# Relational attention and top-2 experts on one core: blocks of 128 targets taken through norm, router and experts two at a time

## The chip, the cores and the metric

One core of one Trainium2 chip runs the whole program. The metric is the device time of one execution in microseconds. Times of an engine, of a wait or of a stretch come from one profiled execution.

## The reference, cut to what matters

3750 nodes of 256 features, 60000 edges sorted by target, 8 relations, 4 heads, 8 experts. Target `dst` is drawn as 3750·u², so low targets have many edges and high targets few.

```python
feat_all = einsum('ni,rhid->rnhd', layernorm(x), conv_weights)      # 8 relations x 256 columns a node
e     = leaky_relu(el[src] + er[dst], 0.2)                          # per edge and head
alpha = exp(e - segment_max(e, dst)) / segment_sum(exp(...), dst)
h     = segment_sum(alpha * feat_src, dst) + h_bias
x     = x + h
t     = layernorm(x)                                                # the tokens
probs = softmax(t @ router_w.T);  rw, re = top_k(probs, 2);  rw = rw / rw.sum()
out   = t + sum_e combine[:, e] * (gelu(t @ w1[e] + b1[e]) @ w2[e] + b2[e])
x     = x + out
```

All of it is float32.

## The kernel before

**Tiles.** The nodes are laid out in reverse order, so targets with few edges come first. 128 consecutive targets are a *window*; there are `NW` = 30. The edges are packed into 528 *slots* of 128, an even number for each window, at least two. 24 slots are a *chunk*: `NC` = 22 chunks. They go through a ring of three buffers of rows (`G_first`, `G_second`, `G_third`, `DEPTH` = 3).

**Stage one** (up to about 330 us): the layer norm, `x @ conv_w` for all relations into DRAM (`node_rows`), the sorting tables, the targets' logits. The change touches only the type of one table here (`brk`, `brkt`, `flag`).

**Stage two, chunk by chunk.** GpSimd (POOL) gathers the 24 slots of a chunk with 24 indirect DMAs, in two halves (`half`, L926 to L940); the first half of chunk c+3 waits until the first 12 slots of chunk c have been summed, the second half for the other 12 (`s_use`). VectorE (DVE) computes the logits of chunk c+1 (`logits`, L1272, which waits for that chunk's gathers), running maxima, carries, and weights, and multiplies 16 of 24 slots by their weights (`weigh`, L1341; ScalarE does the other 8, L1218). TensorE (PE) sums the slots into one PSUM row of targets, `psh`, by a product with a 0/1 matrix (L1118). A *cell* is the part of a window that lies in one chunk: PE opens it (L1009) and closes it (L1013), ScalarE copies it to `hacc` (L1153). At a chunk's end DVE merges the first cell with what `hacc` holds (L1469 to L1477), then weighs slots of the next chunk.

**One window pass a chunk.** At the end of a chunk every engine calls `windows` (L907), which runs the body of one window if one is complete that has not been done (`lo < hi`, where `hi` is the chunk's first window), and none otherwise. After the last chunk `last_windows` runs those that are left, and `window(NW)` is one more pass with experts only. A pass `window(w, w)` does two things that are one window apart: norm, router and combine weights for window w (DVE), and the eight experts for window w-1, whose turned tokens lie in `hacc[:, w, :]`. The pass for w = 0 multiplies zeros. So there are 31 passes. In one:

- PE: `up(e)` is four products into `ph` (weights `w1s`, 128 tokens move: 128 columns), `down(e)` two into `py` (weights `hT`, `w2s` moves: 256 columns). The order is up 0, up 1, down 0, up 2, down 1 and so on. Between them, all in the PSUM bank `psW`: the combine weights turned (L1079), the output biases (L1082), the normalized rows turned (L1088, waits for DVE), the router (L1095).
- ScalarE (ACT): loads the table of Gelu (L1177), two Gelu a expert from `ph` to `hT` (L1186), copies of what PE turned (L1191, L1197, L1198), one Exp for the router (L1202).
- DVE: one accumulation an expert (`add`, L1363), in between 1/denominator, residual, `bn_stats`, three Newton steps for 1/sqrt (L1405 to L1407), the normalized rows (L1409), and after the last `add` most of the softmax, the two maxima and the combine weights (L1423 to L1441). Only then does it come to the logits of the next chunk.
- SyncE (SP): loads the residual rows `xin` two windows ahead and stores `xo`.

Of the kernel before, what the change touches and what calls it, by code (L numbers as in the profile page):

```python
# [24 lines left out]
ALU = mybir.AluOpType  # L25
ACT = mybir.ActivationFunctionType
AX = mybir.AxisListType.X

P = 128
# [22 lines left out]
def gnn_moe(nc, x, edges, dst, conv_w, attn_l, attn_r, h_bias, router_w, w1, b1, w2, b2, out):  # L52
# [28 lines left out]
    assert FULL == NW - 1 and FULL % 4 == 1 and NW < 32 and NC < 32 and P == 128 and E % CP == 0 and D == 2 * P and NW % 6 == 0 and SLOTS % (3 * EG) == 0 and NC % DEPTH == 1  # L81
# [6 lines left out]
    brk_rows = nc.dram_tensor("segment_breaks", [SB * P, P + 1], F32, kind="Internal").ap()  # L88
    xh = nc.dram_tensor("residual_rows", [NP, D], F32, kind="Internal").ap()

    with ExitStack() as ctx:
# [17 lines left out]
        brkt = sb("brkt", [HC, NC, P + 1], F32)  # L109
        flag = sb("flag", [1, 4, SLOTS], F32)  # L110
# [26 lines left out]
        with ExitStack() as c1, ExitStack() as c2:  # L137
# [9 lines left out]
            brk = sb("brk", [P, SB, P + 1], F32, c1)  # L147
# [653 lines left out]
        STAGE = NW + 1  # L801
        hacc = sb("hacc", [P, NW + 2, ROW], F32)
        comb = sb("comb", [P, NW + 1, X], F32)
# [5 lines left out]
        with ExitStack() as c4:  # L809
            G = [G_first, sb("G_second", [P, C, ROW], F32, c4), sb("G_third", [P, C, ROW], F32, c4)]  # L810
            xin = sb("xin", [P, 2, D], F32, c4)
            xo = sb("xo", [P, 4, D], F32, c4)
# [17 lines left out]
            den = sb("den", [P, H], F32, c4)  # L830
            xr = sb("xr", [P, D], F32, c4)
            xn2 = sb("xn2", [P, D], F32, c4)
            stat2 = sb("stat2", [P, 6], F32, c4)
            mv2 = sb("mv2", [P, 2], F32, c4)
            ve = sb("ve", [P, 1], F32, c4)
            guess = sb("guess", [P, 1], I32, c4)
            rs = sb("rs", [P, 1], F32, c4)
            rq = sb("rq", [P, 1], F32, c4)
            xts = sb("xts", [P, KD, P], F32, c4)
            prob = sb("prob", [P, X], F32, c4)  # L840
            pm = sb("pm", [P, 1], F32, c4)
            top = sb("top", [P, 8], F32, c4)
            topi = sb("topi", [P, 8], U32, c4)
            topf = sb("topf", [P, 8], F32, c4)
            mk = sb("mk", [P, 2, X], F32, c4)
            combs = sb("combs", [P, X], F32, c4)
            warm = sb("warm", [1, 1], F32, c4)
            cT = sb("cT", [X, P], F32, c4)
            hT = sb("hT", [P, 2, KD, P], F32, c4)
# [6 lines left out]
            psT, psL, psC, psB = psW[:, 0:2 * P], psW[:, 2 * P:2 * P + X], psW[0:X, 3 * P:4 * P], psW[:, 0:D]  # L856
# [43 lines left out]
            KW = 32  # L900
# [5 lines left out]
            def windows(eng, done, hi, body):  # L906

                lo = eng.snap(done, min_val=0, max_val=NW - 1)
                with eng.If(lo < hi):
                    body(nc.s_assert_within(lo, 0, NW - 2,  # L910
                                            skip_runtime_bounds_check_because="the last window comes later"))
                    eng.reg_add(done, done, 1)

            def last_windows(eng, done, body):
                with eng.Fori(eng.snap(done, min_val=0, max_val=NW - 1), NW) as wv:
                    body(nc.s_assert_within(wv, 0, NW - 1, skip_runtime_bounds_check_because="a window"))

            with nc.Block() as block:
                @block.gpsimd
                def _(eng):  # L920
                    eng.memset(comb[:, 0, :], 0.0).then_inc(s_z, 1)
                    eng.memset(combs[:, :], 0.0).then_inc(s_z, 1)
                    eng.memset(onesr[:, :], 1.0).then_inc(s_z, 1)
                    eng.memset(xo[:, 0, :], 0.0).then_inc(s_z, 1)
# [29 lines left out]
                def _(eng):  # L954
# [12 lines left out]
                    def load(w, place):  # L967
                        eng.dma_start(xin[:, place, :], xh[bass.ds(w * P, P), :]).then_inc(s_xl, 16)

                    def store(w, place):  # L970
                        eng.wait_ge(s_ya, w * (X + 1) + 2 * (X + 1) + 2)
                        eng.dma_start(out[bass.ds(w * P, P), :], xo[:, place, :]).then_inc(s_out, 16)
# [4 lines left out]
                    with eng.Fori(0, FULL // 4) as v:  # L977
                        for u in range(4):
                            w = v * 4 + u
                            eng.wait_ge(s_pv, w * KW + USED)  # L980
                            eng.wait_ge(s_xl, w * 16 + 32)
                            load(w + 2, u % 2)
                            store(w, (u + 1) % 4)
                    store(FULL - 1, FULL % 4)
                    eng.wait_ge(s_ya, (FULL + 2) * (X + 1) + 2)
                    eng.dma_start(out[FULL * P:N, :], xo[0:REST, (FULL + 1) % 4, :]).then_inc(s_out, 16)
                    eng.wait_ge(s_out, 16 * NW + 64)

                @block.tensor
                def _(eng):  # L990
# [57 lines left out]
                    def window(r, w=None):  # L1048
# [495 lines left out]
```

## Time and profile before

| | us |
|---|---|
| median of three runs | 1303.0 (1296.31, 1303.0, 2727.69) |
| profiled execution, its own time | 1297.03 |
| its span in the trace | 1295.1 |

| engine | busy us | share of the span |
|---|---|---|
| PE | 1106.6 | 85% |
| DVE | 880.9 | 68% |
| ACT | 599.5 | 46% |
| POOL | 593.5 | 46% |

The profiled execution's own time is 1.9 us more than its span. Starts in the trace are counted from the beginning of the span; a row of the time line gives start, length, engine, line, operation, out and in, and in brackets the idle time before and what ended it. On PE every float32 product leaves two records (x2 for one product).

### The profile page before, as it was taken

The numbers are of one execution on the slowest core, as the hardware profiler recorded it, in microseconds if no ns is written. First come the engines' busy times: TensorE is split into PE (matmuls) and PEld (weight loads), VectorE is DVE, ScalarE is ACT, GpSimd is POOL, SyncE is SP. The second block draws the span as 40 slices with busy tenths as digits, with TensorE's granted clock in tenths as the row PEclk, the third lists the DMA queues.
The fourth block names the chain that finished last, engine by engine and source line by source line (L and its number), as shares of the span: only waits on it lengthen the run. The fifth ranks groups of instructions, "written<-read, shape, count | busy, mean of one in ns | idle before, by whom it ended". The sixth has DMA issues, their size and how long they took to land.

```text
span 1295.1 us, 25747 instructions
## 1 busy us (share of the span) xinstructions
PE 1106.6 (85%) x5811; PEld 806.2 (62%) x5812; DVE 880.9 (68%) x2688; ACT 599.5 (46%) x1836; POOL 593.5 (46%) x613
## 2 busy tenths in 40 slices
PE   5798999991076889989988898998998899999998
PEld 2355455550044667767766676776776777888887
DVE  7826599992545766766777776776777767566664
ACT  3455322220123545544555555555554555555553
POOL 1113000005677777777777777777777700000000
PEclk9899999996578989999999998998999999999999
DMA  6565677663733343443343343333344530000000
GB/s 239 165 170 188 198 262 247 250 240 111 224 102 98 100 110 105 107 110 101 98 111 102 103 108 106 104 104 99 99 109 110 81 37 10 10 17 16 16 12 6
DMA packets 74846, 148.51 MB, mean 115 GB/s; under 512 B 20969, under 2 KB 48463, under 8 KB 71359
## 3 DMA queue, kind: packets, MB, share of 16 engines
q0 software_dynamic: 25664, 71.30, 21.7%
q1 hardware_dynamic: 34591, 43.31, 10.5%
q10 hardware_dynamic: 14432, 31.95, 7.1%
q8 instruction: 78, 1.28, 0.4%
q14 instruction: 81, 0.66, 0.2%
HBM read 106.31 MB, written 40.22 MB: 113 GB/s over the span
## 4 chain that ended last, share of the span: by engine, by line
PE 36%; DVE 16%; issue 14%; POOL 4%; DVEq 2%; ACT 2%; ACTq 0%; DMA 0%; POOLq 0%
PE psh L1118 17%; PE py L1067 8%; PE ph L1054 6%; POOL G_second L938 2%; POOL G_third L938 2%; DVE rq L1405 1%; DVE xo L1363 1%; DVE rs L1407 1%; DVE rq L1406 1%; PE psW L1088 1%; DVE xn L1409 1%; DVE xo L1371 1%; DVE xr L1390 1%; DVE xr L1386 1%; PE psh L1013 1%
## 5 line engine op out<-in xcount | busy, mean ns | idle before, releaser
L1067 PE MATMUL py<-w2s,hT 128*128 128x256 f32 x992 | 261.0, 386 | 14.1 <-ACT hT L1186 14.0
L1054 PE MATMUL ph<-hacc,w1s 128*128 (+1 forms) x1984 | 262.0, 278 | 0.0
L1054 PEld LDWEIGHTS ph<-hacc,w1s 128*128 128x128 f32 x1984 | 246.6, 191 | 20.9 <-issue 10.3
L1186 ACT ACTIVATE hT<-ph,b1s 128x128 f32<-128x128 f32 x496 | 150.4, 359 | 197.8 <-PE ph L1054 197.8
L506 PE MATMUL psf<-wsb,xnT 128*128 128x512 f32 x480 | 235.7, 619 | 0.0
L938 POOL DMA_INDIRECT G_third<-node_rows,ir x168 | 183.2, 1090 | 49.7 <-issue 48.5
L1363 DVE SCALAR_TENSOR_TENSOR xo<-py,comb,xo 128x256 f32 (+1 forms) x248 | 119.9, 483 | 120.9 <-PE py L1067 79.7
L938 POOL DMA_INDIRECT G_first<-node_rows,ir x168 | 177.5, 1056 | 49.7 <-issue 46.9
L938 POOL DMA_INDIRECT G_second<-node_rows,ir x168 | 173.2, 1031 | 49.8 <-issue 46.7
L1067 PEld LDWEIGHTS py<-w2s,hT 128*128 128x128 f32 x992 | 169.3, 191 | 33.3 <-ACT hT L1186 19.4
L451 ACT COPY fsb<-psf 128x512 f32<-128x512 f32 x120 | 70.4, 587 | 154.4 <-PE psf L506 148.1
L506 PEld LDWEIGHTS psf<-wsb,xnT 128*128 128x128 f32 x480 | 85.0, 195 | 66.7 <-issue 66.2
L1118 PE MATMUL psh<-G_first,OH 128*128 128x260 f32 x384 | 113.7, 448 | 8.1 <-issue 5.8
L370 POOL DMA_INDIRECT G_first<-node_rows,ir x24 | 22.7, 948 | 181.1 <-DMA node_rows<-fsb 174.1
L1118 PE MATMUL psh<-G_second,OH 128*128 128x260 f32 x336 | 94.7, 431 | 7.9 <-issue 5.9
L1118 PEld LDWEIGHTS psh<-G_first,OH 128*128 128x128 f32 x384 | 80.0, 221 | 32.8 <-issue 19.9
L1118 PE MATMUL psh<-G_third,OH 128*128 128x260 f32 x336 | 88.1, 407 | 7.1 <-issue 6.4
L1336 DVE TENSOR_TENSOR OH<-iota_f,dloc 128x512 f32<-128x512 f32 x132 | 86.4, 681 | 0.1
L1118 PEld LDWEIGHTS psh<-G_second,OH 128*128 128x128 f32 x336 | 67.0, 211 | 25.7 <-issue 14.6
L1118 PEld LDWEIGHTS psh<-G_third,OH 128*128 128x128 f32 x336 | 61.7, 195 | 23.7 <-issue 14.2
L1021 PE MATMUL psS<-ident,elog 128*96 128x128 f32 x22 | 7.6, 346 | 79.8 <-DVE elog L1280 79.8
L1218 ACT ACTIVATE G_first<-G_first 128x64 f32<-128x64 f32 x256 | 61.9, 332 | 0.7 <-issue 0.7
(259 smaller groups left out, 1444.2 us busy)
## 6 DMA issues: line engine op xcount, KB each, us to landing
node_rows<-fsb ACTq DMA_DIRECT2D x24, 1040.0 KB, 4.7
dlb<-slot_targets SPq DMA_DIRECT2D x33, 512.0 KB, 4.2
node_rows<-fsb ACTq DMA_DIRECT2D x5, 1024.0 KB, 6.5
residual_rows<-xt SPq DMA_DIRECT2D x5, 768.0 KB, 4.5
xin<-residual_rows SPq DMA_DIRECT2D x30, 128.0 KB
out_dram<-xo SPq DMA_DIRECT2D x29, 128.0 KB
xt<-in_x_dram SPq DMA_DIRECT2D x4, 768.0 KB, 5.1
G_first<-node_rows,ir POOLq DMA_INDIRECT x192
```

Source lines behind the costliest of these rows:

```text
L370: eng.indirect_dma_start(G_first[:, j, :], None, feat_rows, bass.IndirectOffsetOnAxis(ap=ir2[:, j // HALF, j % HALF:j % HALF + 1], axis=0) ...
L451: eng.copy(fsb[:, b, 2 * c:2 * c + 2, 0:D], feature_bank(t, c)[:, :].rearrange("p (r d) -> p r d", r=2)).then_inc(s_fa, 1)
L506: mm = eng.matmul(feature_bank(t, c)[:, :], xnT[:, t % TR, k, :], wsb[:, k, 2 * c:2 * c + 2, :].rearrange("p r d -> p (r d)"), start=(k == ...
L938: eng.indirect_dma_start(G[q // 2][:, q % 2 * HALF + j, :], None, feat_rows, bass.IndirectOffsetOnAxis(ap=ir2[:, q, j:j + 1], axis=0))\
L1013: eng.matmul(bank_of(at), zero16[0:1, 0:P], zero16[0:1, :], start=False, stop=True)\
L1054: mm = eng.matmul(ph[e % 2][:, hh * P:(hh + 1) * P], w1s[:, k, e, hh * P:(hh + 1) * P], hacc[:, bass.ds(r, 1), k * P:(k + 1) * P] .rearran ...
L1067: mm = eng.matmul(py[e % 2][:, 0:D], hT[:, e % 2, hh, :], w2s[:, hh, e, :], start=(hh == 0), stop=(hh == KD - 1))
L1118: eng.matmul(bank_of(at), OH[:, j, :], G[b][:, j, :], start=False, stop=False)\
L1186: eng.activation(hT[:, e % 2, hh, :], ph[e % 2][:, hh * P:(hh + 1) * P], ACT.Gelu, bias=b1s[:, e, hh:hh + 1]).then_inc(s_ge, 1)
L1218: ws = eng.activation(G[b][:, j, h * HD:(h + 1) * HD], G[b][:, j, h * HD:(h + 1) * HD], ACT.Copy, scale=G[b][:, j, D + h:D + h + 1])
L1336: eng.tensor_tensor(OH[:, 4 * q:4 * q + 4, :], iota_f[:, :].unsqueeze(1).to_broadcast([P, 4, P]), dloc[:, bass.ds(c * C + 4 * q, 4)].unsqu ...
L1363: eng.scalar_tensor_tensor(acc, py[e % 2][:, 0:D], comb[:, bass.ds(r, 1), e], acc, ALU.mult, ALU.add).then_inc(s_ya, 1)
```

## The change

Window pairs: `window(r, v)` handles two windows (`J` = 2). The condition for a pass at a chunk's end becomes `lo < (hi >> 1)`: a pair is taken when both windows are complete, at most one pair a chunk. `hacc` and `comb` have one more leading row, so the first pass multiplies zeros for a pair. `up(e)` moves 256 columns, `down(e)` is four products, each Gelu reads 256 columns, `add(e)` is two accumulations, one for each window of the pair; the small steps of norm and router run once over both. `psT`, `psL`, `psC` and `psB` all begin at the start of the bank `psW`, so the turning of the normalized rows now also waits for the addition of the biases. The softmax is gone: maxima and indices are taken from the logits, and the two combine weights are 1/(1+d) and d/(1+d) with d = exp(second - first). The Newton step has four operations in place of three. `xo` has two places of two windows for four of one. The table of segment breaks is bfloat16 (0 or -1e30).

```diff
-        STAGE = NW + 1
-        hacc = sb("hacc", [P, NW + 2, ROW], F32)
+        STAGE = NW + 2
+        NV = NW // 2
+        J = 2
+        hacc = sb("hacc", [P, NW + 3, ROW], F32)
...
-            brk = sb("brk", [P, SB, P + 1], F32, c1)
+            brk = sb("brk", [P, SB, P + 1], BF16, c1)
...
-            def windows(eng, done, hi, body):
+            def pairs(eng, done, hi, body):
-                with eng.If(lo < hi):
+                with eng.If(lo < (hi >> 1)):
...
+                    def both(v, u):
+                        eng.wait_ge(s_pv, v * KW + USED)
+                        eng.wait_ge(s_xl, v * 16 + 32)
+                        load(v + 2, u)
+                        store(v, (u + 1) % 2)
...
                         def up(e):
                             eng.wait_ge(s_ge, r * (2 * X) + 2 * e + 2)
                             for hh in range(KD):
                                 for k in range(KD):
-                                    mm = eng.matmul(ph[e % 2][:, hh * P:(hh + 1) * P],
+                                    mm = eng.matmul(ph[e % 2][:, hh * J * P:(hh + 1) * J * P]
+                                                    .rearrange("p (j n) -> p j n", j=J),
                                                     w1s[:, k, e, hh * P:(hh + 1) * P],
-                                                    hacc[:, bass.ds(r, 1), k * P:(k + 1) * P]
-                                                    .rearrange("p a d -> p (a d)"),
+                                                    hacc[:, bass.ds(r * J, J), k * P:(k + 1) * P],
...
                         def down(e):
-                            eng.wait_ge(s_ya, r * (X + 1) + e + (e > 3) + 1)
-                            for hh in range(KD):
-                                eng.wait_ge(s_ge, r * (2 * X) + 2 * e + hh + 5)
-                                mm = eng.matmul(py[e % 2][:, 0:D], hT[:, e % 2, hh, :],
-                                                w2s[:, hh, e, :], start=(hh == 0), stop=(hh == KD - 1))
+                            eng.wait_ge(s_ya, r * YA + 2 * e + (e > 3) + 2)
+                            for j in range(J):
+                                for hh in range(KD):
+                                    if j == 0:
+                                        eng.wait_ge(s_ge, r * (2 * X) + 2 * e + hh + 5)
+                                    mm = eng.matmul(py[e % 2][:, j * D:(j + 1) * D], hT[:, e % 2, hh, j, :],
+                                                    w2s[:, hh, e, :], start=(hh == 0), stop=(hh == KD - 1))
...
                             if e == 4:
-                                eng.wait_ge(s_xn2, w + 1)
+                                eng.wait_ge(s_xn2, v + 1)
+                                eng.wait_ge(s_ya, r * YA + 4 + 5)
...
-                        do(eng.tensor_reduce(pm[:, :], psL, AX, ALU.max))
-                        eng.tensor_scalar(prob[:, :], psL, pm[:, 0:1], None, ALU.subtract).then_inc(s_sh, 1)
+                        for j in range(J):
+                            do(eng.max(top[:, j, :], psL[:, j, :]), j == J - 1)
+                        eng.tensor_tensor(second[:, :, :], top[:, :, 1:2], top[:, :, 0:1], ALU.subtract)
+                        for j in range(J):
+                            do(eng.max_index(topi[:, j, :], top[:, j, :], psL[:, j, :]), j == J - 1)
+                        do(eng.tensor_copy(topf[:, :, :], topi[:, :, 0:2]))
+                        do(eng.tensor_tensor(mk[:, :, :, :], ..., ALU.is_equal))
                         add(7)
-                        do(eng.tensor_reduce(pm[:, :], prob[:, :], AX, ALU.add))
-                        do(eng.reciprocal(pm[:, :], pm[:, :]))
-                        do(eng.tensor_scalar(prob[:, :], prob[:, :], pm[:, 0:1], None, ALU.mult))
-                        do(eng.max(top[:, :], prob[:, :]))
-                        do(eng.max_index(topi[:, :], top[:, :], prob[:, :]))
...
+                        do(eng.tensor_scalar(share[:, :, 0:1], second[:, :, :], 1.0, None, ALU.add))
+                        do(eng.reciprocal(share[:, :, 0:1], share[:, :, 0:1]))
+                        do(eng.tensor_tensor(share[:, :, 1:2], share[:, :, 0:1], second[:, :, :], ALU.mult))
+                        do(eng.tensor_tensor(mk[:, :, :, :], mk[:, :, :, :], ..., ALU.mult))
+                        eng.tensor_tensor(combs[:, :, :], mk[:, :, 0, :], mk[:, :, 1, :], ALU.add).then_inc(s_cm, 1)
```

On PE, in the pass behind a chunk, these rows stand from the first product of down 0 to up 3. Before:

```order
L1067 MATMUL py<-w2s,hT 128x256
L1066 REGISTER_ALU
L1067 MATMUL py<-w2s,hT 128x256
L1078 REGISTER_ALU
L1079 MATMUL psW<-ident,combs 8x128
L1054 MATMUL ph<-hacc,w1s 128x128 x4
```

and now, with the same names:

```order
L1079 MATMUL py<-w2s,hT 128x256
L1078 REGISTER_ALU
L1079 MATMUL py<-w2s,hT 128x256 x3
L1090 REGISTER_ALU
L1092 MATMUL psW<-ident,combs 8x128 x2
L1065 MATMUL ph<-hacc,w1s 128x256 x4
```

An expert keeps its four products of `up`, now 256 columns wide, and `down` has four in place of two; nothing changes its place.

On DVE, at the end of a pass, these rows follow the last `add` (`xo` accumulates, `pm` and `prob` are the softmax, `combs` the combine weights). Before, the first ten of them, up to the first maximum:

```order
L1363 SCALAR_TENSOR_TENSOR xo<-py,comb,xo 128x256
L1423 TENSOR_REDUCE pm<-prob 128x1
L1356 REGISTER_ALU
L1424 RECIPROCAL pm<-pm 128x1
L1356 REGISTER_ALU
L1425 TENSOR_SCALAR prob<-prob,pm 128x8
L1356 REGISTER_ALU
L1427 MEMSET rq 128x1
L1428 MAX top<-prob 128x8
L1356 REGISTER_ALU
```

and now all of them, up to the copy that ends the pass:

```order
L1385 SCALAR_TENSOR_TENSOR xo<-py,comb,xo 128x256
L1462 TENSOR_SCALAR share<-second 128x2
L1374 REGISTER_ALU
L1463 RECIPROCAL share<-share 128x2
L1374 REGISTER_ALU
L1464 TENSOR_TENSOR share<-share,second 128x2
L1374 REGISTER_ALU
L1465 TENSOR_TENSOR mk<-mk,share 128x32
L1374 REGISTER_ALU
L1467 TENSOR_TENSOR combs<-mk 128x16
L1468 REGISTER_ALU
L1469 ISA
```

The maxima, the indices, the cast and the comparison stand ahead of the last `add` now; behind it are six operations, the copy to `comb` (L1469) being the last, where there were sixteen.

## Rows read from the trace of the kernel before

**Rows 1.** The page: busy time and share by engine; chain by engine

```profile
PE 1106.6 (85%) x5811; PEld 806.2 (62%) x5812; DVE 880.9 (68%) x2688; ACT 599.5 (46%) x1836; POOL 593.5 (46%) x613
...
PE 36%; DVE 16%; issue 14%; POOL 4%; DVEq 2%; ACT 2%; ACTq 0%; DMA 0%; POOLq 0%
```

**Rows 2.** Windows of L1177 (one table load, one Gelu a pass): start:end, length, busy (records)

```profile
332.00:1109.00 777.00, 31.54 (x40) 0.93 0.39 101
1109.00:1296.00 187.00, 17.34 (x22) 1.00 0.04 13
```

**Rows 3.** Time line, PE, from a chunk through its pass to the next chunk

```profile
696.89 2.05 PE L1054 MATMUL ph<-hacc,w1s 128*128 x16
...
714.22 0.28 PE L1009 MATMUL psh<-zero 1*128 1x260 bf16 x1
...
732.12 2.05 PE L1054 MATMUL ph<-hacc,w1s 128*128 x16
```

**Rows 4.** Time line, ACT and PE, last chunk and the passes behind it

```profile
1100.87 7.35 PE L1118 MATMUL psh<-G_first,OH 128*128 128x260 f32 x32 [0.46 <-DVE OH L1336]
...
1126.55 0.29 ACT L1177 ACTIVATE warm<-zrow 1x1 f32<-1x1 f32 x1
...
1278.02 0.29 ACT L1177 ACTIVATE warm<-zrow 1x1 f32<-1x1 f32 x1
```

**Rows 5.** Time line of one pass behind the last chunk, ACT and PE

```profile
1129.40 0.63 ACT L1186 ACTIVATE hT<-ph,b1s 128x128 f32<-128x128 f32 x2 [0.70 <-PE ph L1054]
...
1133.47 1.03 PE L1067 MATMUL py<-w2s,hT 128*128 128x256 f32 x4
...
1135.23 1.05 PE L1067 MATMUL py<-w2s,hT 128*128 128x256 f32 x4
```

**Rows 6.** Groups by line, 1110 to 1290 us: busy, mean ns | idle before

```profile
L1082 PE MATMUL psW<-b2s,cT 8*128 8x256 f32 x22 | 7.6, 426 | 0.0
L1095 PEld LDWEIGHTS psW<-rws,xts 128*128 128x128 f32 x40 | 6.0, 191 | 0.5
...
L1088 PE MATMUL psW<-ident,xn 128*128 128x128 f32 x20 | 4.3, 298 | 3.4 <-DVE xn L1409 3.4
...
L1079 PE MATMUL psW<-ident,combs 128*8 128x128 f32 x11 | 3.0, 273 | 0.0
```

**Rows 7.** Time line, DVE, from the last add of a pass to the next merge

```profile
714.51 0.48 DVE L1363 SCALAR_TENSOR_TENSOR xo<-py,comb,xo 128x256 f32 x1 [0.49 <-PE py L1067]
...
718.14 0.26 DVE L1277 TENSOR_TENSOR eraw<-G_third,er_all 128x96 f32<-128x96 f32 x1
...
733.51 0.42 DVE L1469 TENSOR_TENSOR hacc<-hacc,resc 128x256 f32 x1
```

**Rows 8.** Windows of L1153 (one copy a cell)

```profile
355.00:630.00 275.00, 8.83 (x24) 0.91 0.39 104
```

**Rows 9.** Time line, POOL, the second halves of chunks 1 and 14

```profile
364.68 0.23 POOL L935 TENSOR_TENSOR ir<-el_idx,zero_i 128x12 int32<-128x12 int32 x1
...
796.91 0.27 POOL L935 TENSOR_TENSOR ir<-el_idx,zero_i 128x12 int32<-128x12 int32 x1
```

**Rows 10.** Time line, PE and DVE, the end of the third chunk of a turn

```profile
681.39 0.28 PE L1009 MATMUL psh<-zero 1*128 1x260 bf16 x1 [2.88 <-issue]
...
681.95 0.17 DVE L1441 COPY comb<-combs 128x8 f32 x1
682.25 0.26 DVE L1277 TENSOR_TENSOR eraw<-G_second,er_all 128x96 f32<-128x96 f32 x1
```

**Rows 11.** Time line, PE and DVE, chunk 0, which has no pass, and chunk 1

```profile
366.52 0.26 DVE L1277 TENSOR_TENSOR eraw<-G_second,er_all 128x96 f32<-128x96 f32 x1 [11.42 <-DMA G_second<-node_rows,ir]
...
383.15 0.27 PE L1009 MATMUL psh<-zero 1*128 1x260 bf16 x1
...
385.57 2.36 DVE L1346 TENSOR_TENSOR G_second<-G_second 128x1024 f32<-128x1024 f32 x2
...
412.49 2.05 PE L1054 MATMUL ph<-hacc,w1s 128*128 x16
```

More of the change, by code:

```diff
@@ L976, in _ @@
                     load(1, 1)
[L977 to L987, printed above, removed]
+                    def both(v, u):
[3 more added lines that the diff above has]
+                        store(v, (u + 1) % 2)
+                    with eng.Fori(0, (NV - 3) // 2) as i:
+                        for u in range(2):
+                            both(i * 2 + u, u)
+                    both(NV - 3, 0)
+                    store(NV - 2, 0)
+                    eng.wait_ge(s_ya, (NV + 1) * YA + 4)
+                    eng.dma_start(out[(FULL - 1) * P:FULL * P, :], xo[:, NV % 2, 0, :]).then_inc(s_out, 16)
+                    eng.dma_start(out[FULL * P:N, :], xo[0:REST, NV % 2, 1, :]).then_inc(s_out, 16)
+                    eng.wait_ge(s_out, 16 * (NV + 1) + 32)
                 @block.tensor
@@ L1124, in chunk @@
                         close_cell()
-                        windows(eng, done, now & 31, lambda w: window(w, w))
+                        pairs(eng, done, now & 31, lambda v: window(v, v))
                     load_cells(0)
@@ L1234, in chunk @@
                         copy_cell()
-                        windows(eng, done, now & 31, lambda w: window(w, w))
+                        pairs(eng, done, now & 31, lambda v: window(v, v))
                     breaks(0)
@@ L1399, in window @@
+                        eng.memset(rq[:, :, :], 0.0)
+                        for j in range(J):
+                            do(eng.bn_aggr(mv2[:, j, :], stat2[:, j, :]), j == J - 1)
+                        add_biases()
+                        do(eng.tensor_scalar(ve[:, :, :], mv2[:, :, 1:2], EPS, None, ALU.add))
+                        do(eng.tensor_scalar(guess[:, :, :], ve[:, :, :].bitcast(I32), -0.5, float(0x5f3759df),
                                              ALU.mult, ALU.add))
-                        y = guess[:, :].bitcast(F32)
+                        y = guess[:, :, :].bitcast(F32)
@@ new lines, in window @@
+                            do(eng.tensor_tensor(rs[:, :, :], y, rq[:, :, :], ALU.mult))
+                            y = rs[:, :, :]
+                        for j in range(J):
+                            ins = eng.tensor_scalar(xn2[:, j, :], xr[:, j, :], mv2[:, j, 0:1], rs[:, j, :],
+                                                    ALU.subtract, ALU.mult)
+                            if j == J - 1:
+                                ins.then_inc(s_xn2, 1)
+                            else:
+                                do(ins, False)
@@ L1481, in chunk @@
                                 weigh(c + 1, (b + 1) % DEPTH, q)
-                        windows(eng, done, info & 31, lambda w: window(w, w))
+                        pairs(eng, done, info & 31, lambda v: window(v, v))
                     for q in range(2):
```

251 lines of the change are left out of this document (127 added, 124 removed).

## The prediction

> **What bounds the kernel now.** I read the page first: PE is busy for 85% of the span and holds 36% of the chain that ended last, DVE 16%, and 14% is issue [rows 1]. Then where the passes lie. A pass leaves two records on ACT at L1177: 40 records before 1109 us, 22 after, so 20 passes stand behind chunks and 11 in the tail, which takes 186 of 1295 us [rows 2]. In the tail passes follow each other every (1278.02 - 1126.55)/9 = 16.83 us [rows 4], PE being the engine that everyone waits for, at the full clock (1.00, its 2.4 GHz level) [rows 2]. Behind a chunk a pass holds PE for 714.22 - 696.89 = 17.3 us, and the chunk after it for 732.12 - 714.22 = 17.9 us [rows 3]; over chunks 2 to 20 the same readings give 17.3 (20.4 at the end of each turn of three chunks) and a mean of 16.8. Pass and chunk are thus in series on PE, and chunk c+1 also waits for DVE: after the last `add` of a pass at 714.51, DVE reaches the logits at 718.14, and 15.4 us later the merge [rows 7].
>
> POOL is nearly as long. From the second half of chunk 1 to that of chunk 14 it takes (796.91 - 364.68)/13 = 33.2 us a chunk [rows 9], against 34.4 for chunk and pass together. It is hidden, but only just.
>
> **The PE cost of a pair pass.** Sixteen slot products of 260 columns leave 32 records in 7.35 us, 0.22 us each less the last one's latency, so a record of 256 columns costs 0.217 us [rows 4]. The expert period before is 1135.23 - 1133.47 = 1.76 us [rows 5], for 8 records of 128 and 4 of 256 columns: PE streams columns, and nothing else ends the wait. After the change an expert has 8 records of 256 in `up` and 8 in `down`: 16 x 0.217 = 3.47 us for two windows, against 3.52. Wider products by themselves give nearly nothing. What is shared is the rest of a pass, 16.83 - 8 x 1.76 = 2.75 us. From the tail's groups it is biases 7.6/11 = 0.69, router loads 6.0/10 = 0.60, rows turned 0.43 with 0.34 of waiting for DVE, combine weights 0.27, and the start of the next pass, which waits for Gelu's table [rows 6]. In a pair all these products stand twice: 2 x (0.69 + 0.60 + 0.43 + 0.27) = 4.0 busy, of which about 0.8 is latency that overlaps the next product, as it does now, and both waits go: the rows turned are wanted after 11 blocks of 1.73 us, 19 us into the pass, and DVE needs about 17. I take 3.2. A pair pass is 8 x 3.47 + 3.2 = 31.0 us, against 33.7 for two passes. Ends for this unknown: 30.1 (all small products hidden) and 33.7 (nothing shared).
>
> Gelu: two of 128 columns take 0.63 us [rows 5]; of 256 at most twice, 1.26, beside 1.73 us of `up`. Covered. DVE: 16 adds of 0.48 and some 45 others, about 20 us in 31. Covered.
>
> **One pass more in work.** 31 single passes become 16 pair passes, 15 pairs and one for experts only, so 32 windows of columns. In the tail terms: 31 x 16.83 = 522 before, 15 x 31.0 + 29.4 (the last has no router and no turning) = 494 after. Gain 28 us.
>
> **The end of a pass on DVE.** Behind the last `add` sixteen operations become six (see the order). From 714.51 to 718.14 is 3.63 us [rows 7]; now a second add of 0.5 and six operations of about 0.2 make 2.4. The chunk after a pass shortens by 1.2 us: 16.8 to 15.6. That maxima and indices are now ahead of the last `add` costs nothing while PE does `down 7`, 1.73 us; without that cover it would be those 1.2 us again. The fourth Newton operation (0.2 us, three times) lies beside PE likewise.
>
> **Which chunks have a pair.** Chunks 0 to 7 have 24 cells in 8 chunks [rows 8], two new windows a chunk, which is just a pair a chunk. Later windows have more edges. Sorting the reference's targets and packing them as the kernel does gives as first window of chunks 8 to 21: 17, 19, 20, 21, 23, 24, 25, 26, 27, 27, 28, 28, 29, 29. So pairs go behind chunks 1 to 10, 12, 13, 15 and 18, fourteen in all; chunks 11, 14, 16, 17, 19, 20 and 21 have none; pair 14 and the last pass are the tail.
>
> A chunk without a pass before it isn't free. DVE weighs slots until 385.57 + 2.36 = 387.9, 3.4 us after the merge, and only then comes to the next logits [rows 11]; with the 15.4 us of rows 7 that is 18.8 from merge to merge.
>
> **The walk through stage two.** The first pass starts at 412.5 as before [rows 11]. Then 14 pair passes x 31.1 (the tail's 31.0 and 0.1 for the start) = 435.4; the turn's end behind a pass, 3.1 x 3 (chunks 2, 5, 8) = 9.3 (PE's first product after such a pass stands 2.88 us in issue [rows 10]); 14 chunks after a pass x 15.6 = 218.4; chunks 12, 15, 17 x 18.8 = 56.4. Chunk 18 needs the rows of chunk 19. POOL can't gather ahead of the ring: by the same walk chunk 14 is half summed at 993, so the gathers of 17 start then, and 18, 19, 20, 21 follow at 33.3 us, ending at 1060, 1093, 1127 and 1160. DVE starts 1.9 us after a chunk's gathers (366.52 against 364.68 [rows 9, 11]), so chunk 18 takes 23.6 in place of 18.8 and chunk 20, waiting for 21, takes 20.3. Chunk 21 alone is 15 (11.9 before, but now DVE and ACT still weigh its slots). Sum so far 412.5 + 435.4 + 9.3 + 218.4 + 56.4 + 23.6 + 20.3 + 15 = 1190.9. Tail: 31.1 + 29.4 + 3.5 (adds and store) = 64.0. 1254.9. PE waits more in the chunks without a pass, and chunks 0 and 1 ran partly at half clock when it did; I add 3 us. Span 1258, and with the 1.9 us around it 1260 us, against the profiled execution's own 1297.0: -2.9%. That execution lies 0.5% under the median of the runs shown.
>
> **Small edits.** The bfloat16 break table halves four loads that lie beside the lookups of stage one: nothing, 1 us either way. SP's waits are one pair long for `xin` and `xo` in place of one window, and a store has most of a 47 us chunk to land: nothing. The new wait of the turned rows for the biases ends some 6 us before they are wanted.
>
> The Trainium skill's page "Runtime: NRT & Kernel Launch" (Instruction fetch mechanics) says that a taken branch to code outside the fetched window stalls until it is fetched. By that rule every chunk without a pair, which jumps over the body, would pay. Of the jump over the body in chunk 0 the trace shows nothing on PE: the next cell opens at 383.15, right behind the last [rows 11]; of the long jump back at a turn's end it shows 2.88 us on PE and 0.3 us on DVE [rows 10]. By that rule PE would pay some 3 us in each of six chunks, under the 3.4 us that DVE owes there anyway, and the sum would stay as it is.
>
> **The rivals.**
> 1. *The pair pass shares nothing.* A wait in `psW` (four uses of one bank, in series), in `py` or for Gelu fills what was shared: 33.7 us a pass, 16 x 2.7 = 43 us more, less the 10 us that POOL's waits give back: 1293. For it: one bank serves all. Against: every one of its users has slack of microseconds in the walk above.
> 2. *Slower: the ring starves the end.* During pair passes POOL stands still, since PE frees slots at 47 us a chunk and POOL needs 33. From the last gather to the end remain 1.9 + 13.9 + 15 + 64 = about 95 us, so the change is slower than before when the last gather ends after 1203, 43 us later than in the walk; it decides when chunk 14 comes later than 1036. If the last eight chunks all waited a full gather from 985: 985 + 8 x 33.3 + 2 passes behind them (62) + 64 = 1378. Halfway to the walk, 1325, is its time. For it: the ring holds three chunks. Against: chunks 11 and 14, which have no pass, each hand POOL an early start.
> 3. *Jumps over the body stall DVE* as the far jump back stalls PE, 2.88 us [rows 10], in the six chunks without a pair before the last: 17 us, 1277. For: PE's and ACT's far jumps do stall. Against: 0.3 us on DVE at its far jump, and no stall on PE at chunk 0's jump over the body. A stall like that on PE alone is covered by the 3.4 us for which DVE is late there.
> 4. *The change forms fewer pairs in the chunks* (windows close later than I count): two more pairs in the tail cost little on PE but the chunks they leave are bound by POOL, up to 15 us: 1275.
>
> **How the numbers follow.** Forecast 0.71; rival 1 0.13; rival 2 0.05; rival 3 0.06; rival 4 0.05. A measurement of this kernel tells about 2% from no change, so the borders are 1277 and 1329 against the median, 1271 and 1323 against the profiled execution. Faster: nearly all of the forecast and a part of rivals 3 and 4, 0.74. Within 2%: rival 1 and the rest, 0.21. Slower: rival 2, 0.05. The range starts at 1240 (16 passes x 0.9 less, and no clock loss) and ends at 1286 (passes of 32.6); rival 2 and half of rival 1 are left out.
>
> **What the profile after would show.** Passes in the tail 31 us apart and an expert period of 3.47 us; no idle PE before the turned rows; ACT's two records a pass, 28 before the end of the last chunk and 4 behind it; DVE's logits 2.7 us after PE ends a pass; POOL idle in long pieces from about chunk 4 on, waiting for PE's slot sums; the last gather at 1160. The prediction is wrong if the expert period is above 3.6 us, if the last gather ends after 1200, or if merges of chunks without a pass lie more than 22 us apart before chunk 18.

## The result and the profile after

| | before | after |
|---|---|---|
| median | 1300.6 us (1296.31, 1298.27, 1303.0, 2727.69) | 1260.5 us (1256.9 to 1265.4, four runs) |
| profiled execution, its own time | 1297.03 us | 1256.92 us |
| its span | 1295.1 us | 1254.8 us |
| ratio | | 0.9709, 95% interval 0.9671 to 0.9747 |

Faster by 2.9%. Ratios are taken from fast runs alone, so the one of 2727.69 us is not in them. The page of the changed kernel: busy time by engine, the granted clock, PE's instruction queue, the chain by engine, and three groups of part 5.

```profile
PE 1077.5 (86%) x4886; PEld 782.5 (62%) x4887; DVE 791.2 (63%) x2156; ACT 504.5 (40%) x1491; POOL 587.3 (47%) x613
...
PEclk9899999997567999999999999999899899898899
...
q8 instruction: 85, 1.39, 0.5%
...
PE 54%; POOL 8%; issue 7%; DVE 2%; ACT 1%; DMA 1%; ACTq 0%; DVEq 0%; POOLq 0%
...
L1385 DVE SCALAR_TENSOR_TENSOR xo<-py,comb,xo 128x256 f32 (+1 forms) x256 | 112.6, 480 | 184.2 <-PE py L1079 182.7
L1204 ACT ACTIVATE hT<-ph,b1s 128x256 f32<-128x256 f32 x256 | 107.0, 468 | 237.6 <-PE ph L1065 237.6
...
L940 POOL TENSOR_TENSOR ir<-el_idx,zero_i 128x12 int32<-128x12 int32 x42 | 11.1, 264 | 130.8 <-PE psh L1136 130.3
```

Against [rows 1], PE lost 29 us and DVE 90 us of busy time, and DVE's share of the chain fell from 16% to 2%. Before, the chain ran through DVE in the first half of a pass behind a chunk, where the turned rows waited for the norm; now PE comes from its own products to them. The chain in order of time (start, length, what), first of the kernel before, then of the changed one:

```profile
708.42 0.55 DVE xn L1409
709.02 0.44 PE psW L1088 x2
```

```profile
429.25 1.73 PE py L1079 x8
430.98 0.44 PE psW L1106 x4
```

Behind a pass DVE still comes last, for some 3 us up to the next logits. POOL stands 130.3 us for PE's slot sums, as it does when pairs free the ring in steps of 46 us. Passes lie where they were predicted (windows of L1195, start:end, length, busy and records, clock, DMA share, GB/s; two records a pass): 14 behind chunks, two in the tail.

```profile
332.00:1109.00 777.00, 22.07 (x28) 0.95 0.36 97
1109.00:1255.00 146.00, 3.15 (x4) 0.93 0.22 37
```

The time line of PE, then one expert period in the tail:

```profile
410.25 3.72 PE L1065 MATMUL ph<-hacc,w1s 128*128 x16
...
440.88 0.28 PE L1020 MATMUL psh<-zero 1*128 1x260 bf16 x1
...
456.10 3.72 PE L1065 MATMUL ph<-hacc,w1s 128*128 x16
488.04 0.28 PE L1020 MATMUL psh<-zero 1*128 1x260 bf16 x1 [1.24 <-issue]
...
1208.25 1.89 PE L1065 MATMUL ph<-hacc,w1s 128*128 x8
...
1211.70 0.60 PE L1106 MATMUL psW<-ident,xn 128*128 128x128 f32 x4
```

A pass inside a turn holds PE for 440.88 - 410.25 = 30.63 us, and the chunk after it for 456.10 - 440.88 = 15.2. At the end of a turn the pass takes 488.04 - 456.10 = 31.9. An expert period is 3.45 us, and the turned rows at 1211.70 wait for nothing.

The time line of DVE at the end of that first pass, against [rows 7]:

```profile
441.18 0.88 DVE L1385 SCALAR_TENSOR_TENSOR xo<-py,comb,xo 128x256 f32 x2 [0.54 <-PE py L1079]
...
443.15 0.17 DVE L1469 COPY comb<-combs 128x16 f32 x1
443.45 0.26 DVE L1295 TENSOR_TENSOR eraw<-G_first,er_all 128x96 f32<-128x96 f32 x1
```

The logits start 443.45 - 440.88 = 2.6 us after PE ended the pass.

What isn't as predicted lies where a chunk has no pair. Time lines of PE and DVE around the end of chunk 11 (the merge behind it at 873.54) and at three later places:

```profile
873.54 0.42 DVE L1497 TENSOR_TENSOR hacc<-hacc,resc 128x256 f32 x1
...
881.20 0.39 PE L1020 MATMUL psh<-zero 1*128 1x260 bf16 x1 [8.99 <-issue]
881.73 5.03 PE L1136 MATMUL psh<-G_first,OH 128*128 128x260 f32 x12
...
886.70 2.79 PE L1136 MATMUL psh<-G_first,OH 128*128 128x260 f32 x12
886.97 0.42 DVE L1305 TENSOR_TENSOR_SCAN fw<-bkc,psS 96x128 f32<-96x128 f32 x1 [7.28 <-PE psS L1032]
...
995.85 0.39 PE L1020 MATMUL psh<-zero 1*128 1x260 bf16 x1 [8.44 <-issue]
...
1088.12 0.26 DVE L1295 TENSOR_TENSOR eraw<-G_second,er_all 128x96 f32<-128x96 f32 x1 [9.05 <-DMA G_second<-node_rows,ir]
...
1159.48 0.26 DVE L1295 TENSOR_TENSOR eraw<-G_first,er_all 128x96 f32<-128x96 f32 x1 [9.33 <-DMA G_first<-node_rows,ir]
```

At the end of a turn whose last chunk has no pair, PE has all its data and yet starts nothing for 9 us: at 881.20, 995.85 and 1082.93 (8.53 there). DVE, which needs the transposed logits from PE, then waits 7.28 us too. That is more than the 3.4 us which DVE owes. The wait takes TensorE's clock with it: behind it twelve records of slot products take 5.03 us at 881.73, and 2.79 us at 886.70. From 996 to 1001, right behind the wait that ends at 995.85, the granted clock is 0.50, its 1.2 GHz level. Chunk 12 takes 25.3 us from merge to merge, and chunk 15 25.3, where 18.8 was predicted. Inside a turn, chunk 17, also behind a chunk without a pair, takes 16.8, with no such wait of PE at L1020. At the end of the last turn, behind which no jump back follows, PE's wait is 3.38 us (at 1176.99).

### The profile page after: what moved, and what is told of

Read it like the earlier page. It is cut to its first block, busy times and chain, and to the rows that moved or that the text cites. A ratio compares the mean times of both kernels' runs of the same rounds, so it can differ in the third digit from the quotient of the medians.

```text
span 1254.8 us, 21403 instructions
## 1 busy us (share of the span) xinstructions
PE 1077.5 (86%) x4886; PEld 782.5 (62%) x4887; DVE 791.2 (63%) x2156; ACT 504.5 (40%) x1491; POOL 587.3 (47%) x613
## 3 DMA queue, kind: packets, MB, share of 16 engines
q8 instruction: 85, 1.39, 0.5%
## 4 chain that ended last, share of the span: by engine, by line
PE 54%; POOL 8%; issue 7%; DVE 2%; ACT 1%; DMA 1%; ACTq 0%; DVEq 0%; POOLq 0%
PE ph L1065 17%; PE py L1079 16%; PE psh L1136 15%; POOL G_third L943 4%; POOL G_second L943 2%; POOL G_first L943 2%; PE psW L1097 1%; ACT G_first L1236 1%; PE psW L1113 1%; PE psh L1024 1%; DMA G_first<-node_rows,ir 1%; PE psW L1106 0%; DVE xo L1385 0%; PE psh L1020 0%; PE psS L1045 0%
## 5 line engine op out<-in xcount | busy, mean ns | idle before, releaser
L1079 PE MATMUL py<-w2s,hT 128*128 128x256 f32 x1024 | 243.0, 380 | 0.0
L1065 PE MATMUL ph<-hacc,w1s 128*128 (+1 forms) x1024 | 242.6, 382 | 0.1
L1385 DVE SCALAR_TENSOR_TENSOR xo<-py,comb,xo 128x256 f32 (+1 forms) x256 | 112.6, 480 | 184.2 <-PE py L1079 182.7
L1079 PEld LDWEIGHTS py<-w2s,hT 128*128 128x128 f32 x1024 | 193.4, 190 | 25.7
L1065 PEld LDWEIGHTS ph<-hacc,w1s 128*128 128x128 f32 x1024 | 189.6, 190 | 30.9 <-issue 5.7
L1204 ACT ACTIVATE hT<-ph,b1s 128x256 f32<-128x256 f32 x256 | 107.0, 468 | 237.6 <-PE ph L1065 237.6
L1136 PE MATMUL psh<-G_first,OH 128*128 128x260 f32 x384 | 107.6, 431 | 8.0 <-issue 6.5
L1136 PE MATMUL psh<-G_second,OH 128*128 128x260 f32 x336 | 87.2, 404 | 5.6 <-issue 4.8
L1136 PEld LDWEIGHTS psh<-G_second,OH 128*128 128x128 f32 x336 | 61.4, 195 | 22.2 <-issue 13.4
L940 POOL TENSOR_TENSOR ir<-el_idx,zero_i 128x12 int32<-128x12 int32 x42 | 11.1, 264 | 130.8 <-PE psh L1136 130.3
```

What stands on the lines that cost most here:

```text
L1065: mm = eng.matmul(ph[e % 2][:, hh * J * P:(hh + 1) * J * P] .rearrange("p (j n) -> p j n", j=J), w1s[:, k, e, hh * P:(hh + 1) * P], hacc[: ...
L1079: mm = eng.matmul(py[e % 2][:, j * D:(j + 1) * D], hT[:, e % 2, hh, j, :], w2s[:, hh, e, :], start=(hh == 0), stop=(hh == KD - 1))
L1136: eng.matmul(bank_of(at), OH[:, j, :], G[b][:, j, :], start=False, stop=False)\
L1204: eng.activation(hT[:, e % 2, hh, :, :].rearrange("p j n -> p (j n)"), ph[e % 2][:, hh * J * P:(hh + 1) * J * P], ACT.Gelu, bias=b1s[:, e, ...
L1385: eng.scalar_tensor_tensor(acc, py[e % 2][:, j * D:(j + 1) * D], comb[:, bass.ds(r * J + j, 1), e], acc, ALU.mult, ALU.add).then_inc(s_ya, 1)
```

## The experiments

Each kernel is the changed one with one edit unless it says otherwise. Times are medians, ratios go against the kernel before. "Fetches" are the packets of PE's instruction queue, some 16 KB each (1.39 MB in 85), between 412 and 1109 us; "turn waits" are PE's idle time at L1020 put down to issue, from the view of waits. That queue q8 is PE's follows from long_loop and skip_split below: they change PE's code alone, and against skip_b2 the packets of q8 rise from 2 to 44 and 57, those of the other instruction queue, q14, stay at 58 to 60.

### No pass behind one of the three chunks

The windows left waiting are taken one chunk later; the loop of PE has two bodies of a pass in place of three.

```diff
-                        pairs(eng, done, now & 31, lambda v: window(v, v))
+                        if b != 2:
+                            pairs(eng, done, now & 31, lambda v: window(v, v))
```

**skip_b2** (b == 2, the last chunk of a turn). 

> The changed kernel with no pass, and no code of one, behind the third chunk of each turn, where PE jumps back to the start of the loop. Theory: PE stands about 9 us at the jump back whenever no pass runs ahead of it, so at seven turns' ends; 6 to 7 us of each reach the end, so the span is about 45 us over that of skip_b1 (near 1270 us). Rival: the 9 us need the jump over a long body right ahead of the jump back; then this kernel, which has no body there, shows 1 to 3 us of idle PE at the jump back and a span within 10 us of skip_b1.

Measured 1220.8 us, 0.9409 (0.9369 to 0.945). The wait is the rival's, but both missed the time: the span is 1218.9 us, 26 under that of skip_b1. **skip_b1** (b == 1): 

> The changed kernel with no pass behind the second chunk of each turn (chunks 1, 4, 7 and so on). Theory: the changed kernel loses time where chunks without a pass come late and in a row: there it waits for gathers (9.1 and 9.3 us on DVE), and at the end of a turn without a pass PE stands 9 us. With passes behind chunks 2, 3, 5, 6 ... 20, 21 every turn ends with a pass and POOL is never held for long: no gather wait after chunk 2, PE's wait at a turn's end under 3 us, a span of about 1226 us, 2.3% under the changed kernel. Rival: when the passes run is indifferent, since PE is the bound and has the same products; span 1250 to 1260.

Measured 1246.3 us, 0.9615 (0.9563 to 0.9666), between the theory's 1226 and the rival's 1250. **skip_b0** (b == 0, the last chunk of all keeps its pass): 

> The changed kernel with no pass and no body behind the first chunk of each turn (chunks 0, 3, 6 and so on; the last chunk keeps its body). Passes behind chunks 1, 2, 4, 5 ... 19, 20. Theory (what matters is that PE's loop holds two bodies, so that it isn't fetched again, and that chunks without a pass are spread and not at the end): 24 to 33 packets in queue q8, no wait of PE at a turn's end after the first, no gather wait over 2 us after chunk 2, and 1214 to 1226 us, as skip_b2 (1220.8). Rival (skip_b2 gained by having no pass at the jump back): over 1235 us.

Measured 1228.8 us, 0.9478 (0.9456 to 0.95): 3 us over the theory's range and clear of the rival. The view of waits, one line of PE at the ends of turns, first of the changed kernel, then of skip_b2:

```profile
PE psh L1020 <- issue: 35.6, 8, 9.0
```

```profile
PE psh L1020 <- issue: 2.9, 1, 2.9
```

and that instruction queue in the same window of both (packets, MB, share), changed kernel first:

```profile
q8 instruction: 58, 0.95, 0.6%
```

```profile
q8 instruction: 2, 0.03, 0.0%
```

PE went on fetching its code in the turns of the changed kernel, and of the kernel before (58 packets there too). With two bodies it hardly does, wherever the third is left out (11 packets in skip_b1, 12 in skip_b0). The turn waits are gone but for one of 2.8 us in each of skip_b1 (478.17) and skip_b0 (712.68). The one wait of skip_b2 isn't at a turn's end: it is the 2.86 us at 382.97, behind chunk 0, the only chunk of that kernel that jumps over a body. The changed kernel has it too (3.24 us at 383.05), skip_b0, which has no body there, hasn't, and it costs nothing, since what comes next waits for gathers anyway (DVE at 397, 12.8 us).

skip_b1 missed its number for another reason: chunks 1 and 2 without a pass ran into the gathers (14 us of DVE at 430), and the first pass came at 444.7 in place of 410.5 in skip_b2; three passes are left for the tail in both.

skip_b0 is 8 us behind skip_b2 although it has one pass less in the tail. Its trace shows where: its turns end behind a pass, and the chunk there takes 47.4 to 49.7 us from merge to merge with its pass, against 44.8 to 46.1 inside a turn. ACT stands 3.5 to 4.6 us in issue at its first copy behind the jump back, and PE waits for ACT at L1045, 6.3 us in all from 450 us on, where it waits 1.1 us in skip_b2. ACT's wait is nearly as long in skip_b2 (3.3 to 4.1 us), but there it follows a chunk without a pass. No run takes it away, so its share of the 8 us stays open.

### A jump over a third body, or just more code

**jump_b2**: skip_b2 with the third body in the code, jumped over each time (`now & 1` has no window to offer).

```diff
-                        pairs(eng, done, now & 31, lambda v: window(v, v))
+                        pairs(eng, done, (now & 31) if b != 2 else (now & 1), lambda v: window(v, v))
```

> As skip_b2, but the body of the pass stands behind the third chunk and its condition is never true, so that PE jumps over it and then back. Theory (jump back without a pass ahead of it): the same time as skip_b2 within 5 us. Rival (two jumps in a row, each to code that isn't there yet): 9 us of idle PE here against 1 to 3 in skip_b2, and a span 30 to 45 us longer than skip_b2.

Measured 1262.5 us, 0.9736 (0.9691 to 0.9782): 41.7 us over skip_b2 for code that never runs, as the rival has it. The third body stands in the code of ACT and DVE again too; it is PE that stands in issue and for which DVE waits. Time line, and the wait and queue as above:

```profile
465.94 0.39 PE L1020 MATMUL psh<-zero 1*128 1x260 bf16 x1 [9.25 <-issue]
...
699.14 0.39 PE L1020 MATMUL psh<-zero 1*128 1x260 bf16 x1 [8.72 <-issue]
...
1152.85 0.28 PE L1020 MATMUL psh<-zero 1*128 1x260 bf16 x1 [3.19 <-issue]
```

```profile
q8 instruction: 60, 0.98, 0.6%
```

Six waits of 8.2 to 9.3 us, and the last of 3.2, where the body is jumped over but no jump back follows, since the loop ends. Passes last the same 30.63 us in both. The seven stretches of PE between passes that hold a turn's end are longer by 5.6, 6.8, 7.2, 7.2, 6.4, 4.8 and 3.0 us, together 41.1: the whole difference of the spans (1260.0 - 1218.9). So a wait of 9 costs 5 to 7: DVE's debt covers a part, and the half clock behind it (granted clock 0.50 from 466 to 471) adds some.

**long_loop**: skip_b2 with PE's loop over two turns (six chunks and four bodies), nothing jumped over at its end.

```diff
-                    with eng.Fori(0, TURNS) as i:
-                        for b in range(DEPTH):
-                            chunk(i * DEPTH + b, b)
+                    for b in range(DEPTH):
+                        chunk(b, b)
+                    with eng.Fori(0, TURNS // 2) as i:
+                        for t in range(2 * DEPTH):
+                            chunk(i * (2 * DEPTH) + DEPTH + t, t % DEPTH)
```

> skip_b2 (no pass and no body of one behind the third chunk of a turn) with PE's loop alone written out over two turns: six chunks and four bodies in it, one turn ahead of it. Nothing is jumped over at a turn's end. Theory (PE's loop no longer fits where its instructions are held, so each time round all of it is fetched again and the jump back waits): the packets of the instruction queue q8 rise from 24 to 60 or more, PE stands up to 9 us at the jump back of the loop, which comes three times, and the time is 5 to 20 us over skip_b2's 1220.8. Rival (the wait needs a jump over a body and a jump back in a row): no wait of PE over 1 us at any turn's end, time within 4 us of skip_b2.

Measured 1238.4 us, 0.9524 (0.949 to 0.9559), 17.6 over skip_b2. Time line and queue:

```profile
691.01 0.39 PE L1020 MATMUL psh<-zero 1*128 1x260 bf16 x1 [6.29 <-issue]
...
914.36 0.39 PE L1020 MATMUL psh<-zero 1*128 1x260 bf16 x1 [7.01 <-issue]
```

```profile
q8 instruction: 44, 0.72, 0.4%
```

The fetches are back without any jump over a body at the end of the loop, and the waits with them, once for each jump back: the loop runs three times and jumps back twice, not three times as expected. The time is inside the theory's 5 to 20 us.

**skip_split**: skip_b2 with each product of `up` cut in two, so that only the number of instructions grows.

```diff
-                                for k in range(KD):
-                                    mm = eng.matmul(ph[e % 2][:, hh * J * P:(hh + 1) * J * P] ...
+                                for j in range(J):
+                                    for k in range(KD):
+                                        mm = eng.matmul(ph[e % 2][:, (hh * J + j) * P:(hh * J + j + 1) * P], ...
```

> The kernel without the pass behind the third chunk of a turn (1220.8 us, loop of PE never fetched again) with each up product of 256 columns cut into two of 128, all else the same: no jump is added or removed, only 64 more float32 products stand in PE's loop (381 in place of 317; the kernel before has 327 and is fetched again every turn, the changed one 393). Theory, the loop's length decides whether PE's instructions are fetched again: packets of PE's instruction queue between 412 and 1109 us go from 2 to 50 or more, PE stands 3 to 9 us in issue at a turn's end, and the time is 1220.8 + 8.6 (the price of the cut found in the changed kernel) + seven turns of 3 to 9 us = 1250 to 1290 us. Rival, the jump over a third body is what costs: 2 to 10 packets, no such wait, 1226 to 1232 us.

Measured 1236.8 us, 0.9527 (0.9491 to 0.9563). Waits of the span and queue:

```profile
PE psh L1020 <- issue: 21.1, 8, 3.5
```

```profile
q8 instruction: 57, 0.93, 0.6%
```

The length alone brings the fetches back: theory. The time misses both numbers, because the plain jump back costs a wait of 3 us here (2.8 to 3.5), and that one is covered: the seven stretches with a turn's end are together 2 us longer than those of skip_b2, the passes 0.48 us each (31.11 against 30.63, 16 of them, 7.7). That is for the profiled executions, 10.6 us apart by their spans; the medians are 16 apart. With a body jumped over right before the jump back it is 9. That these are two fetches in a row, one behind each jump, is argued and not shown; the 3.2 us at the last turn's end of jump_b2, a body jumped over without a jump back, fit it. Two things stay open: why the plain jump back of long_loop takes 6.3 and 7.0 us where that of skip_split takes 3, and whether both jumps in a row would also cost 9 us in a loop that isn't fetched again; no run has that.

The Trainium skill ("Runtime: NRT & Kernel Launch", Instruction fetch mechanics) gives PE's instruction memory as 128 KiB, 2048 instructions, filled in blocks of 16 KiB. The packets here have that size. The statement there that a taken branch out of the window stalls agrees with the waits in jump_b2 (8.2 to 9.3 us), long_loop (6.3 and 7.0) and skip_split (2.8 to 3.5). The Trainium skill's same section also states that a long kernel needn't fit, since crossing a block is mostly hidden. For this loop that depends on the jumps: in the profiled executions not fitting costs some 2 us besides the longer passes in skip_split, and 41.1 us in jump_b2.

### The parts of the change

**split_up**: the changed kernel with the same cut. 

> The changed kernel with each up product of 256 columns cut into two of 128, as before the change; the pairs stay, and so does all else. Theory (PE streams columns, weight loads hide beside them): the expert period goes from 3.45 to about 3.50 us, the time up by no more than 6 us (0.5%). Rival (the wider product gives the gain by halving the weight loads, 0.19 us each): eight loads more for each expert show at least in part, from 0.4 us an expert, 50 us and more.

Measured 1269.1 us, 0.9778 (0.9734 to 0.9821), 8.6 over the changed kernel, more than the theory's 6 and far from the rival's 50. A pass takes 31.11 us in place of 30.63, 16 times: wide products by themselves bring 1.6% of a pass.

**late_indices**: `add(7)` again ahead of the indices, the cast and the comparison.

```diff
+                        add(7)
                         eng.memset(rq[:, :, :], 0.0)
...
-                        add(7)
```

> The changed kernel with the two indices, the cast and the comparison of the router moved back behind the last add of a pass, where the kernel before had them. Theory (DVE's rest behind the last add stands on the path to the next chunk's logits, as the prediction had it): some 1.0 us more from PE's end of a pass to the logits, so 10 to 13 us more in all (14 chunks after a pass, the gathers hiding two or three), 1271 to 1274 against 1260.5. Rival (PE has enough slot products to do until then): under 3 us.

Measured 1269.2 us, 0.977 (0.9737 to 0.9804): 8.7 over the changed kernel, somewhat under the theory's 10 to 13 and clear of the rival: DVE's rest behind a pass is on the path. Some of it is given back at the last gather wait (3.4 us in place of 9.3).

**single_router**: the kernel before with the new router arithmetic alone.

```diff
-                        do(eng.tensor_reduce(pm[:, :], psL, AX, ALU.max))
-                        eng.tensor_scalar(prob[:, :], psL, pm[:, 0:1], None, ALU.subtract).then_inc(s_sh, 1)
+                        do(eng.max(top[:, :], psL))
+                        eng.tensor_tensor(second[:, :], top[:, 1:2], top[:, 0:1], ALU.subtract).then_inc(s_sh, 1)
...
```

> The kernel before, single windows, with the change's router arithmetic alone: maxima, indices and masks from the logits ahead of the last add, no softmax. Theory: behind the last add ten operations of 0.2 us less, 1.9 us less from a pass to the next chunk's logits in 20 chunks; but a chunk and a pass then take 32.5 us where POOL's gathers take 33.3, so POOL takes over as the bound of the chunks and gives back part: 15 to 30 us less than before, 1270 to 1285. Rival (it is the pairs that shorten the path there, the router's form doesn't matter): within 6 us of before.

Measured 1267.4 us, 0.9754 (0.9721 to 0.9787): 33 us of the change's 40 without a single pair, and 3 us under the theory's range: POOL does not take over, DVE waits for no gather after 397.6. The chunk after a pass takes 15.4 us in place of 16.8 on average, 19 times, and passes in the tail follow each other after 16.2 in place of 16.83. The pairs add 7 us net by the medians, not clear of noise, as the intervals of the two ratios overlap (0.9671 to 0.9747 and 0.9721 to 0.9787). Without the third body they add 47 (1220.8 us).

**single_skip_b2**: the kernel before without the pass behind the third chunk. 

> The kernel before, single windows, with no pass and no body behind the third chunk of a turn, so 13 passes behind chunks and 18 from the last chunk on. Theory (without pairs the passes left over are paid in the tail, and POOL becomes the bound of the chunks): no PE wait at the turns' ends and few packets in q8, but chunks of 33.3 us to about 1070 us and 18 passes of 16.8 us behind them: about 1370 us, 5% slower than before. Rival (the fetching of PE's loop is what the kernel before pays, and dropping it pays here as it does with pairs): 1270 us or less.

Measured 1361.1 us, 1.0482 (1.0451 to 1.0513), the theory's 1370 within 9 us. Fetches fall to 5 here too, but single windows lose a third of their places. Waits of the span:

```profile
DVE eraw L1279 <- DMA G_second<-node_rows,ir: 85.7, 7, 14.0
```

Two passes a turn of some 99 us leave the chunks to the pace of the gathers, and the tail takes 300 us. A pair holds two windows, so skip_b2 loses no place that it needs.

**half_gather**: half of the gathers. The kernel leaves out every second gather from chunk 3 on, so what it returns is not the layer's output; DVE waits for the gathers that are left.

```diff
-                        for j in range(HALF):
+                        for j in range(0, HALF, 2 if few else 1):
```

> The changed kernel with every second gather left out from chunk 3 on, so that POOL needs 17 us a chunk and not 33 (half of the slots then hold rows of an earlier chunk; all else is computed as before). Theory: the gather waits in chunks 18 and 20 (9.05 and 9.33 us on DVE) go; PE's own wait at the turn's end ahead of chunk 18 (8.5 us), hidden beside the first, shows, so 9 to 14 us less than 1260.5. Rival (the bound at the end is PE's fetching and DVE alone): under 4 us.

Measured 1245.8 us, 0.9591 (0.9556 to 0.9625), 14.8 under the changed kernel, 11.6 by the spans of the profiled executions (1243.2 against 1254.8). Both gather waits of the end are gone, PE's waits of 8.50 and 3.28 us at the last two turn ends stay. Chunk 20 falls from 28.2 to 16.3 us, chunk 18 only from 25.7 to 24.0, since there the wait for gathers lay behind one for code.

## Why the prediction was right, and where it was not

- **Forecast 1260 for the profiled execution, which took 1256.9; the median is 1260.5.** That it is so near is luck in part. The stretches of the walk in which the sum was too high come to 20 us, those in which it was too low to 20 us, and 3 us were allowed for the clock on top.
- **Pass, 31.0 (31.1 in a chunk):** 30.63, a little nearer to its lower bound. The 14 passes take 428.8 us, not 435.4. Period 3.45 against 3.47. Rival 1 is out: no wait in `psW` or for Gelu.
- **Turn's end behind a pass, 3.1:** 1.1 (waits of 1.24, 1.00, 0.80). The 2.88 us of [rows 10] were taken over whole; the row doesn't say what covers it. 6 us too high over three turns.
- **Chunk after a pass, 15.6:** 15.2 on average. Right, and so is DVE's 2.7 (2.6). The prediction set 1.2 us a chunk against these edits, 17 us in all; in single_router the same arithmetic without pairs, where no second `add` takes some of it back, gives 1.5 us a chunk and 0.6 us a pass of the tail, 33 us.
- **Which chunks have pairs:** as predicted, all fourteen. Rival 4 is out.
- **The step that failed: "PE would pay some 3 us in each of six chunks, under the 3.4 us that DVE owes there anyway, and the sum would stay as it is."** PE pays 9 us where such a chunk ends a turn and the jump back follows, 3.4 us at the end of the last turn, and nothing inside a turn behind chunks 16 and 19 (in the longer loop of split_up 3.0 and 6.9 us at these two places). Chunk 12 and chunk 15 cost 6.5 us more each than the 18.8 of the sum, chunk 17 2 us less. The place was that of rival 3, but the engine was PE, not DVE. The evidence against was read for more than it shows: chunk 0's jump over the body is inside the first turn, followed by no jump back, and in the changed kernel the same jump shows 3.24 us. The price was taken from a row with one jump, behind a pass that runs; nothing in the kernel before shows both jumps in a row, and the upper bound should have been more than that row. The time lost also holds TensorE's half clock behind each of these waits, an estimated 2.2 us of work at a time (5.03 against 2.79); the prediction had 3 us for the clock in all.
- **Gathers at the end:** waits of 9.05 and 9.33 us in the chunks where the walk put them, but longer. Chunk 18 takes 25.7 against 23.6, chunk 20 28.2 against 20.3. Here PE was ahead of the walk and the last gather was not: the merge ahead of chunk 20 is at 1146.8, in the walk at 1155.6, and DVE goes on at 1159.5, in the walk some 1.9 us after 1160. So what was gained before was given back in the wait. That the last gather lands where the walk has it is luck too: chunk 17's gathers start at 980.3 and not at 993 (POOL, L940), five chunks of them take 172 us and not 166.5, and DVE waits 7 us behind the last issue (1151.39 + 0.95) and not 1.9. Rival 2 is this mechanism; it set 65 us for it, and half_gather gives 14.8.
- **Tail, 64.0:** 30.5 + 29.3 and what follows, from 1191.13 to 1254.8, 63.7.

By place: start -2.2, passes -6.6, turn ends behind passes -6.0, the ten chunks 2 to 10 and 13 -3.9, chunks 11 and 12 +5.6, 14 and 15 +5.1, 16 to 18 -1.4, 19 to 21 +9.7, tail -0.3, clock -3; measured less predicted, together -3.

## What to carry to other kernels

Look at the engine's instruction queue in a profile before adding code to a loop: packets that keep coming in a steady loop went with the waits at its jumps here, and a body that fires seldom was worth leaving out altogether (1260.5 to 1220.8 us, the fastest kernel found). Price an idle "issue" at a jump together with what stands on both sides of it: it was 0.8 to 1.2 us behind a pair's pass and 2.8 to 3.1 behind a single window's, 3 or 6 to 7 for the jump back alone, and 8 to 9 with a body jumped over just before. A sum that hits the total can still have a wrong step, so compare it stretch by stretch.

## What was not expected of the hardware

- PE's loop of 317 products (skip_b2) is hardly fetched again (2 packets in 697 us), while one of 327 products, that of the kernel before, is (58 packets). If length alone decides, as skip_split has it, the border lies between the two. One of 381 products (skip_split) needs 57, one of 393 (the changed kernel) 58: the number of packets hardly grows with the length beyond it.
- Code that never runs cost 41.7 us (jump_b2), though a turn takes 116 us there.
- Nearly the same fetches, 57 packets against 60, cost about 2 us in the profiled execution of skip_split and about 40 in that of jump_b2. The wait at the jump decides, not the traffic.
